# A fused retention and ternary feed-forward kernel: retention in half tiles of 64 tokens, state products in other PSUM banks, and TensorE's program without a loop

### What is the reference?

```python
def reference(x, ctx, w_gate, w_up, w_down):          # x, ctx: (16, 512, 512)
    # retention, 16 heads of 32: q from layernorm(x), k and v from ctx
    q = _xpos(split(_layernorm(x)), downscale=False)
    k = _xpos(split(ctx), downscale=True)
    scores = einsum('bhsd,bhtd->bhst', q, k) * D      # D[n, m] = gamma_h ** (n - m) for n >= m, else 0
    x = x + einsum('bhst,bhtd->bhsd', scores, split(ctx))
    # feed-forward, inner size 2048
    h = _layernorm(x)
    gate = silu(_act_quant(h) @ _weight_quant(w_gate).T)
    up = _act_quant(h) @ _weight_quant(w_up).T
    return x + _act_quant(gate * up) @ _weight_quant(w_down).T
```

### Which lines change?

Retention of a tile is split into two halves of 64 tokens. Scores are computed only between queries and keys of the same half (64 x 64 blocks, in 256 columns of each of the four banks); the state gets a third slot, MID, for the middle of the tile, and both halves' queries are multiplied with the state ahead of them. The state products of the two halves go to the two up banks of `gu_ps`, are made at the end of the step before, and VectorE adds them at the start of its step. The blocks of the attention are laid out over four banks in an order that puts groups 2 and 3 on other column blocks. One mask operation takes the place of two. The small operation of `scales` is another instruction. TensorE's steps are written out for all tiles; the other engines keep their loops. The same edits in the steps of the weight preparation are left out below.

```diff
+SUB = P // 2
...
-        causal_sb = sb("causal_sb", [P, 2, 512])
+        causal_sb = sb("causal_sb", [P, 1, GR * SUB])
...
-        sm = sb("sm", [P, HPG, 512])
-        st = sb("st", [P, 2, P])
-        oT = sb("oT", [P, H])
+        sm = sb("sm", [P, HPG, GR * SUB])
+        st = sb("st", [P, 3, P])
+        MID = 2
+        oT = sb("oT", [P, 2, 2 * P])
...
-        oT_ps, on_ps, st_ps, dn_ps = at_ps[:, 0, :], at_ps[:, 1, :], at_ps[:, 2, 0:P], at_ps[:, 0, :]
+        sc_ps, oT_ps = at_ps[:, :, 0:GR * SUB], at_ps[:, :, 0:P]
+        on_ps, dn_ps = at_ps[:, 1, :], at_ps[:, 0, :]
+        st_ps = [gu_ps[:, 1, 512 * h:512 * h + P] for h in range(2)]
...
-                wait(pool, attn_done, n.times(1, -1))
+                wait(pool, state_product, n.times(1, -1))
...
-                a.activation(oT[:, :], oT_ps, ACT.Copy).then_inc(attn_copied, 1)
+                a.activation(oT[:, :, :].rearrange("p u (b n) -> p b u n", b=4),
+                             oT_ps.rearrange("p b (u n) -> p b u n", u=2), ACT.Copy).then_inc(attn_copied, 1)
...
-            def mask_scores(n, pair):
+            def mask_scores(n):
 
                 if n.i is None and n.k == 0:
                     dve.wait_ge(causal_loaded, 16)
                 wait(dve, attn_done, n.times(1, 0))
-                wait(dve, scores_done, n.times(4, 4))
-                v.tensor_tensor(sm[:, 2 * pair:2 * pair + 2, :], at_ps[:, 2 * pair:2 * pair + 2, :],
-                                causal_sb[:, :, :], ALU.mult).then_inc(masked, 1)
+                wait(dve, scores_done, n.times(1, 1))
+                v.tensor_tensor(sm[:, :, :], sc_ps, causal_sb[:, :, :].to_broadcast([P, HPG, GR * SUB]),
+                                ALU.mult).then_inc(masked, 1)
 
             def update_state(n):
+
                 c = n.chunk()
-                if c == CH - 1:
-                    return
-                wait(dve, state_product, n.states(c + 1))
+                wait(dve, state_product, n.times(1, 1))
+                wait(dve, attn_done, n.times(1, 0))
                 if c == 0:
-                    v.tensor_copy(st[:, 0, :], st_ps).then_inc(state_updated, 1)
+                    v.tensor_copy(st[:, MID, :], st_ps[0]).then_inc(state_mid, 1)
                 else:
-                    v.tensor_tensor(st[:, c % 2, :], st_ps, st[:, (c - 1) % 2, :], ALU.add).then_inc(state_updated, 1)
+                    v.tensor_tensor(st[:, MID, :], st_ps[0], st[:, (c - 1) % 2, :], ALU.add).then_inc(state_mid, 1)
+                if c < CH - 1:
+                    wait(dve, state_mid, n.times(1, 1))
+                    v.tensor_tensor(st[:, c % 2, :], st_ps[1], st[:, MID, :], ALU.add).then_inc(state_updated, 1)
...
-                v.tensor_scalar(sgu[:, n.k % 4, :], wdq[:, GATE:UP + 1], astep[:, n.k % 8:n.k % 8 + 1], None,
+                v.tensor_tensor(sgu[:, n.k % 4, :], wdq[:, GATE:UP + 1], astep[:, n.k % 8:n.k % 8 + 1].to_broadcast([P, 2]),
...
                 if early(s):
                     return early_step(s)
                 n = s + LAG
+                if n.exists():
+                    update_state(n)
                 if (n + 2).exists():
                     ln1_stats(n + 2)
                     ln1_wait(n + 2)
                 if (n + 2).exists():
                     ln1_aggregate(n + 2)
                 if n.exists():
-                    mask_scores(n, 1)
-                    mask_scores(n, 0)
+                    mask_scores(n)
                 if s.exists():
                     product(s, 0)
-                if n.exists():
-                    update_state(n)
                 if (n - 1).exists():
                     scale_x(n - 1)
                 if s.exists():
...
             def transpose_qk(n):
                 wait(pe, q_rotated, n.times(1, 1))
-
-                wait(pe, state_updated, (n - 1).states(min((n - 1).chunk(), 2) + 1))
                 for g in range(GR):
                     last = nc.tensor.transpose(qT_ps[:, P * g:P * (g + 1)], qr[:, P * g:P * (g + 1)], ident[:, :])
                 last.then_inc(q_transposed, 1)
                 wait(pe, k_rotated, n.times(1, 1))
+                if (n - LAG - 1).exists():
+
+                    wait(pe, prod_done, n.times(2, -2 * LAG))
                 for g in range(GR):
                     last = nc.tensor.transpose(kT_ps[:, P * g:P * (g + 1)], kr[:, n.k % 2, P * g:P * (g + 1)],
                                                ident[:, :])
                 last.then_inc(k_transposed, 1)
+            def state(n):
+
+                slot = n.k % 4
+                halves = range(2) if n.chunk() < CH - 1 else range(1)
+                for g in range(GR):
+                    for h in halves:
+                        for j in range(HPG):
+                            r, head = slice(SUB * h, SUB * (h + 1)), slice(P * g + HD * j, P * g + HD * (j + 1))
+                            last = mm(st_ps[h][HD * j:HD * (j + 1), HD * g:HD * (g + 1)], kr[r, n.k % 2, head],
+                                      c_sb[r, slot, head], start=True, stop=True)
+                last.then_inc(state_product, 1)
+
+            def scores(n):
+                wait(pe, qkT_copied, n.times(1, 1))
+
+                wait(pe, x2_done, n.times(1, 0))
+                if (n - LAG - 1).exists():
+                    wait(pe, y_done, n.times(1, -LAG - 1))
+                for g in range(GR):
+                    for h in range(2):
+                        for j in range(HPG):
+                            r, cols = slice(HD * j, HD * (j + 1)), slice(P * g + SUB * h, P * g + SUB * (h + 1))
+                            last = mm(at_ps[SUB * h:SUB * (h + 1), j, SUB * g:SUB * (g + 1)], kT[r, cols], qT[r, cols],
+                                      start=True, stop=True)
+                last.then_inc(scores_done, 1)
+
+            def attn_block(g, h, j):
+
+                c, b, u = j ^ (g // 2), 2 * (g // 2) + h, g % 2
+                return at_ps[HD * c:HD * (c + 1), b, SUB * u:SUB * (u + 1)]
+
+            def attend(n):
+
+                slot, c = n.k % 4, n.chunk()
+                if early(n - LAG):
+                    pe.wait_ge(state_mid, n.k + 1)
+                    pe.wait_ge(masked, n.k + 1)
+                for g in range(GR):
+                    for h in range(2):
+                        for j in range(HPG):
+                            r, head = slice(SUB * h, SUB * (h + 1)), slice(P * g + HD * j, P * g + HD * (j + 1))
+                            mm(attn_block(g, h, j), c_sb[r, slot, head], sm[r, j, SUB * g:SUB * (g + 1)],
+                               start=(g % 2 == 0), stop=False, skip_group_check=True)
+                for g in (0, 2, 1, 3):
+                    for h in range(0 if c > 0 else 1, 2):
+                        for j in range(HPG):
+                            r, q = slice(HD * j, HD * (j + 1)), slice(P * g + SUB * h, P * g + SUB * (h + 1))
+                            last = mm(attn_block(g, h, j), st[r, MID if h else (c - 1) % 2, HD * g:HD * (g + 1)],
+                                      qT[r, q], start=False, stop=True, skip_group_check=True)
+                last.then_inc(attn_done, 1)
+
             def transpose_attn(n):
+
                 wait(pe, attn_copied, n.times(1, 1))
                 for g in range(GR):
-                    last = nc.tensor.transpose(on_ps[:, P * g:P * (g + 1)], oT[:, P * g:P * (g + 1)], ident[:, :])
+                    block = on_ps[:, P * g:P * (g + 1)].rearrange("p (a b e) -> p a b e", a=2, b=2)
+                    if g >= 2:
+                        block = block[:, :, ::-1, :]
+                    last = nc.tensor.transpose(block, oT[:, g % 2, P * (g // 2):P * (g // 2 + 1)], ident[:, :])
                 last.then_inc(attn_natural, 1)
-
-            def scores(n):
-                wait(pe, qkT_copied, n.times(1, 1))
-
-                wait(pe, attn_copied, n.times(1, 0))
-                wait(pe, x2_done, n.times(1, 0))
-                if (n - LAG - 2).exists():
-                    wait(pe, y_done, n.times(1, -LAG - 1))
-                for g in range(GR):
-                    for j in range(HPG):
-                        cols, r = slice(P * g, P * (g + 1)), slice(HD * j, HD * (j + 1))
-                        done = mm(at_ps[:, j, cols], kT[r, cols], qT[r, cols], start=True, stop=True)
-                        if g == GR - 1:
-                            done.then_inc(scores_done, 1)
-
-            def state(n):
-                slot, c = n.k % 4, n.chunk()
-                wait(pe, c_loaded[slot], n.uses(4, 16) + 16)
-
-                wait(pe, masked, n.times(2, 1))
-                if c < CH - 1:
-                    for g in range(GR):
-                        for j in range(HPG):
-                            head = slice(P * g + HD * j, P * g + HD * (j + 1))
-                            last = mm(st_ps[HD * j:HD * (j + 1), HD * g:HD * (g + 1)], kr[:, n.k % 2, head],
-                                      c_sb[:, slot, head], start=True, stop=True)
```

(41 more changed lines are left out.)

### What did one profiled run look like?

The page is one execution under the profiler, slowest core; times in us unless marked ns, Lnnn a source line. Parts: engine busy times, 40 slices in busy tenths (PEclk is TensorE's granted clock), DMA queues, the critical chain, the costliest instruction groups (busy, mean ns, idle before and its releaser), DMA issues.

```text
span 1057.7 us, 27901 instructions
## 1 busy us (share of the span) xinstructions
PE 982.5 (93%) x11014; PEld 558.0 (53%) x11014; DVE 823.9 (78%) x1440; ACT 687.5 (65%) x670; POOL 624.0 (59%) x903
## 2 busy tenths in 40 slices
PE   2457999999999999999999999999999999999995
PEld 2334555555555555555555555555555555555531
DVE  4888878787887778787888878887887878787752
ACT  4785666765676667666666666676667656766562
POOL 4766556665765566566665756676566656756200
PEclk9758999999999999999999999999999999999997
DMA  9922434443444444344434443444344434442332
GB/s 362 380 64 54 93 99 92 101 106 86 98 96 100 103 89 99 94 107 89 101 91 92 110 93 95 91 105 103 90 92 98 109 93 91 102 101 55 62 75 59
DMA packets 201310, 111.59 MB, mean 105 GB/s; under 512 B 171344, under 2 KB 171344, under 8 KB 200144
## 3 DMA queue, kind: packets, MB, share of 16 engines
q1 hardware_dynamic: 201168, 109.61, 41.4%
HBM read 50.86 MB, written 16.78 MB: 64 GB/s over the span
## 4 chain that ended last, share of the span: by engine, by line
PE 83%; DVE 8%; issue 5%; ACT 3%; DMA 1%; SPq 0%; DVEq 0%; ACTq 0%
PE gu_ps L878 21%; PE at_ps L892 19%; PE gu_ps L869 18%; PE at_ps L828 6%; PE at_ps L853 6%; PE at_ps L859 4%; PE at_ps L815 3%; PE at_ps L804 2%; PE at_ps L808 2%; DVE sm L569 2%; PE at_ps L841 1%; DMA ffn<-in_w_gate_t 1%; DVE wgu L685 1%; ACT ffn L469 1%; ACT ffn L449 1%
## 5 line engine op out<-in xcount | busy, mean ns | idle before, releaser
L449 ACT ACTIVATE ffn<-ffn,hqs 128x2048 f32<-128x2048 f32 x64 | 128.3, 2004 | 206.9 <-DVE hqs L644 206.9
L869 PE MATMUL gu_ps<-wgu,xqT 128*128 128x512 bf16 x1024 | 244.1, 382 | 10.7 <-ACT ffn L444 6.2
L878 PE MATMUL gu_ps<-wgu,xqT 128*128 128x512 bf16 x1024 | 244.7, 382 | 0.0
L892 PE MATMUL at_ps<-stage_up 128*128 128x512 bf16 x1024 | 233.9, 382 | 8.3 <-DMA stage_up<-ffn 8.3
L346 POOL TENSOR_TENSOR ve<-mv,eps 128x1 f32<-128x1 f32 x64 | 15.4, 241 | 323.3 <-DVE mv L596 323.3
L618 DVE TENSOR_TENSOR ffn<-gu_ps,ffn 128x1024 f32<-128x1024 f32 x128 | 156.1, 1219 | 60.3 <-PE gu_ps L878 49.8
L569 DVE TENSOR_TENSOR sm<-at_ps,causal_sb 128x1024 f32<-128x1024 f32 x128 | 150.9, 1217 | 65.9 <-PE at_ps L828 62.9
L444 ACT ACTIVATE ffn<-gu_ps,sgu 128x1024 f32<-128x1024 f32 x128 | 142.0, 1109 | 58.1 <-PE gu_ps L869 54.8
L869 PEld LDWEIGHTS gu_ps<-wgu,xqT 128*128 128x128 bf16 x1024 | 99.8, 98 | 121.8 <-ACT ffn L444 19.5
L892 PEld LDWEIGHTS at_ps<-stage_up 128*128 128x128 bf16 x1024 | 100.7, 98 | 117.7 <-DMA stage_up<-ffn 9.4
L624 DVE TENSOR_REDUCE pmax<-ffn 128x1 f32<-128x1024 f32 x128 | 154.9, 1210 | 2.3
(11 more groups left out here) (78 smaller groups left out, 1287.3 us busy)
## 6 DMA issues: line engine op xcount, KB each, us to landing
x_sb<-in_x SPq DMA_DIRECT2D x64, 256.0 KB, 2.6
c_sb<-in_ctx SPq DMA_DIRECT2D x64, 256.0 KB, 2.6
out<-ffn SPq DMA_DIRECT2D x64, 256.0 KB, 2.5
tab<-in_tables SPq DMA_DIRECT2D x8, 512.0 KB, 11.6
ffn<-in_w_gate_t SPq DMA_DIRECT2D x4, 1024.0 KB, 11.9
stage_up<-in_w_up_t SPq DMA_DIRECT2D x4, 1024.0 KB, 17.7
ffn<-in_w_down_t SPq DMA_DIRECT2D x4, 1024.0 KB, 7.0
xqT<-xq SPq DMA_TRANSPOSE x64, 2.4
```

The source lines that it names most:

```text
L449: a.activation(pr[:, t.k % 2, :], pr[:, t.k % 2, :], ACT.Copy, scale=hqs[:, t.k % 2:t.k % 2 + 1], bias=MAGIC).then_inc(h_rounded, 1)
L869: last = mm(gu_ps[:, 0, 512 * c:512 * (c + 1)], xqT[:, t.k % 4, k, :], wg[:, k, 1024 * half + 512 * c:1024 * half + 512 * (c + 1)], start= ...
L878: last = mm(gu_ps[:, 1, 512 * c:512 * (c + 1)], xqT[:, t.k % 4, k, :], wu[:, k, 1024 * half + 512 * c:1024 * half + 512 * (c + 1)], start= ...
L892: last = mm(dn_ps, hqT[:, t.k % 2, k, :], wd[:, k, :], start=(k == 0), stop=(k == KB - 1))
```

### How long did it take before?

| | |
|---|---|
| time, median of 3 runs | 1060.17 us (1059.94 to 1061.84) |
| the profiled execution's own time | 1059.56 us, span 1057.7 us |
| TensorE busy | 982.5 us (93%), 11014 matmul records |
| VectorE busy | 823.9 us (78%) |
| ScalarE busy | 687.5 us (65%) |
| GpSimd busy | 624.0 us (59%) |
| TensorE in the chain that ended last | 83% |
| granted clock, mean | 0.974 |

### What happened to the run time?

The kernel now needs 0.66% more time.

The changed kernel took 1066.85 us (median of 4 runs, 1065.4 to 1068.56) against 1060.59 us for the kernel before on the same chip: ratio 1.0066, 95% interval 1.0052 to 1.0079. It is slower by about 6 us, where 55 us less was forecast.

What follows compares the result with a forecast made beforehand. The prediction took TensorE to bound the kernel. Shorter retention groups would gain about 0.85 us on each of 64 tiles, 55 us, with turns counted as nothing: 1,060 less 55 gives 1,005 us, range 968 to 1,048 us.

Steps and rivals of the forecast that it cites:

- TensorE is the bound: Steady stretch: TensorE's records cover 395.28 of 400 us, VectorE's 321.69, ScalarE's 267.25, so TensorE's own groups set the time.
- A record would cost 8.5 to 10 ns and a group 0.55 to 0.63 us: TensorE's four retention groups: 64 half-size records each at the old state group's pace, about 2.2 us a tile against 3.1.
- the 0.85 us counted: TensorE's retention groups: gain forecast on each of 64 tiles, 55 us in all.
- Eight blocks run side by side, so half the work takes a quarter of the time: Retention groups on TensorE: eight blocks overlapping as four already did, so a record's share of time falls to a quarter.
- At a turn the two effects cancel: Where engine loops turn: removing TensorE's 0.92 us loss offsets the up product's new wait for VectorE's state update; counted as nothing.
- VectorE's update and mask are done about 1 us earlier than needed: VectorE's state update before the up product, mask half a gate product earlier: both done about 1 us ahead of need.
- Writing out TensorE's program: TensorE's loop turn: the written-out program removes its own loss of 0.92 us; no net gain counted.
- The strongest way to the other side: TensorE's retention groups: one record per 16 ns, or four blocks with overhead; groups 1.03 us or more, 1,100 us; slower 0.11.

### Why was the prediction wrong?

**The main cause in one place.** The change cuts TensorE's arithmetic for retention and doubles its records, and each of the halved records costs 10.6 to 13.6 ns, where 8.5 to 10 ns were forecast. So the four groups of a full step went from 3.4 to 3.2 us, and a sequence of four steps takes 59.93 us where it took 59.89 us: no gain. The 6 us of loss come from the place where VectorE's loop of eight steps goes back to its top (a turn). The up product now waits for a state update which is VectorE's first work of the step. VectorE is silent there for 3.5 to 4.1 us, so the six steps at a turn take 17.9 to 19.5 us, 10.7 us more in all than before; an earlier first tile gives 3.2 us back. With VectorE's steps written out as well the changed kernel took 1046.22 us for 1066.85.

**TensorE is the bound (right).** It was busy for 395 of 400 us before and 391 after, and the 56 us taken off VectorE's work shortened nothing. In the old order the margin was thin: with a scores group of half the queries and half the keys that group was 0.48 us shorter, but the step only 0.1 us, since TensorE then waited 0.20 us for ScalarE.

**A record would cost 8.5 to 10 ns and a group 0.55 to 0.63 us (wrong, the step that sank the forecast).** Measured: state products 0.68 us, scores 0.84, scores times values 0.79, state times queries 0.87. The prediction took the 8.5 ns of the old state group, whose records have the same 32 moving columns on 128 rows, as a pace for others. With state groups left out where a sequence begins or ends, 2.2 us a tile was forecast; the starts give 3.0 us (0.61 for the state products, 0.84, 0.79, and 0.77 for the state times the queries). Before it was 3.1 us. So 0.1 us remains of the 0.85 us counted, and the ordinary steps do not show even that over a sequence, since the product behind the transposes of k starts 0.10 us later than before. The 0.8 us a tile that did not come are 51 us over 64 tiles, the most of the 61 us between forecast and measurement; the turns are the next term.

**Eight blocks run side by side, so half the work takes a quarter of the time (half right).** The blocks do overlap: the same 64 records of the scores with 128 columns took 1.14 us, where four blocks at a time would need 1.7 us (estimated from the 0.11 us of one transpose of 128 columns on the whole array). But the time of the scores had not gone with their columns in the first place. In the old kernel, half the queries brought the scores group from 1.10 to 1.05 us; half the keys with them brought it to 0.62 us. What paced it was the width of its weights, 128 columns on a row group. In the new kernel half the queries or half the keys each give 0.79 us for 0.84, so 64 records of the scores have a floor near 0.8 us. The two walls differ, and the change moved the scores from one to the other. The two groups of the attention, 1.03 and 1.01 us before, were not varied in this way, and what paced them is not shown.

The Trainium skill, "TensorE: Matmul & The Clock Gate", section "The mechanism" of part 3, gives for a pack with one matmul on each block a span of one matmul's duration and some 4 ns for each further block. Carried over to 64 records on eight blocks, as an estimate from that figure, the starts would cover about 0.26 us. The runs give 0.79 us with 32 columns, 12.3 ns from record to record, each with a weight load of its own. The same page, section "Wait — 56ns, not 53.3ns?", says that start to start never falls below about 25 ns for small matmuls; here records with their own weight loads follow each other every 10.6 to 13.6 ns, so that floor does not hold for records on different blocks.

**At a turn the two effects cancel (wrong).** The prediction saw VectorE's silence of 3.47 us at a turn and TensorE's own pause of 0.92 us, expected the removal of the one and the new wait for the other to balance, and put the sum at nothing. In the old kernel gate 0, scores, up 0 and gate 1, about 6.5 us of TensorE's work, needed nothing new from VectorE, and 3.47 us of silence ended in waits of 0.18 and 0.67 us behind the mask. In the new one only gate 0 and the scores come ahead of the first wait, and TensorE waits 2.16 us for the state and 0.93 us for the mask. That is 3.1 us against 1.8 us with the old kernel's own pause. The turn steps are 0.8 to 3.2 us longer than the same ones before.

The six turn steps are together 21.7 us longer than six ordinary ones. Of that, 13.0 us are TensorE's waits for the state update (1.8 to 2.4 us at each turn), 2.8 us its waits for the mask (at three of them), and at the other three the granted clock fell to the 1.2 GHz level near the end of the wait and stayed there for 3.4 us. At that level a gate product takes 3.59 us for 1.90 (measured with TensorE's loop put back), so those 3.4 us cost an estimated 1.7 us at each of the three. In the trace of the old kernel the granted clock stayed at the 2.4 GHz level through all six turns. With TensorE's and VectorE's loops both gone the old kernel takes 1048.42 us (11 us less) and the new one 1046.22 us (20 us less).

**VectorE's update and mask are done about 1 us earlier than needed (right in ordinary steps).** The update ends 1.8 us ahead of the up product and the mask 1.2 us ahead of the second half of the gate product. At a turn the silence of 3.85 us falls ahead of the update, and what exceeds the 1.8 us, about 2 us, is TensorE's wait.

**Writing out TensorE's program (undervalued).** It was put down as removing 0.92 us a turn. With TensorE's steps back in a loop, the changed kernel took 1102.17 us, 35 us more: TensorE's pause at a turn is 4.13 us, and the granted clock falls to the 1.2 GHz level in it. 26 of the 35 us are in the six turn steps, the other 9 us in steps between. The pause was 0.92 us in the old kernel, whose steps have little more than half the records; that the number of records makes the difference is not shown.

The trace shows these silences as time without a wait. The Trainium skill, "Runtime: NRT & Kernel Launch", section "Instruction fetch mechanics", says that a taken branch to a target outside the instruction window makes the engine load that page by DMA before it goes on. The runs agree in that writing an engine out removes its pauses, on VectorE in both kernels and on TensorE, though no run here shows the loading itself as their cause.

**The strongest way to the other side (not the one that came).** It was 16 ns or more a record and 1100 us. Records took up to 13.6 ns, enough to eat the gain and not enough for a loss by themselves.

**What stays open.** What makes up the 11 to 14 ns of a record: that the engine takes in a weight load and a product, or the hand-over from one block to the next. The state products went from 8.5 to 10.6 ns a record with half the rows, which neither explains by itself. Why VectorE is silent a second time, ahead of the mask, at five of the six turns (1.4 to 2.4 us) is open too; TensorE's waits for the mask are only 2.8 of the 21.7 us. And what lets the first tile finish 3 us earlier in the changed kernel was not examined.

### What carries over to other kernels?

Before cutting small products into more and smaller ones, find out what paces the group: try half the moving columns and half the weight columns by themselves. If the time hardly moves, the number of records or the width of the weights sets it, and work taken out of the array is not time. Then read the length of the whole step as well as that of the group: the next engine may be waiting just behind. When an engine runs in a loop, look at the step where it turns, and count how much work the bounding engine has ahead of its first wait on that engine; moving such a wait forward exposes the pause, and writing out one engine does not help with the loop of another.

### What did the runs show of the hardware that was not expected?

- A scores group of 32 fp32 records of 32 x 128 weights takes 1.10 us with 128 moving columns and 1.05 us with 64; with 64 weight columns and 64 moving columns it takes 0.62 us.
- 64 records on eight blocks take 0.79 us with 32 moving columns, 0.84 with 64, 1.14 with 128, and 0.79 with 32 weight columns.
- The pause of TensorE where its loop turns was 0.6 to 1.0 us in the old kernel, with about 190 records a full step, and 3.9 to 4.7 us with the changed steps in a loop, with about 320. VectorE's, with a much shorter program, was 2.9 to 3.5 us in the old kernel and 3.5 to 4.1 us in the changed one.
